# Moving shared-expert blocks from the end of an attention and expert kernel to the stretch ahead of the expert jobs

## What was changed

Four half-blocks of quarter 1 (gate and up are the halves) go around the logits of the last tile and the token counts; the rest of quarter 1 and its down projection are interleaved otherwise with `place_tokens`. The gate and up matmuls of the first four blocks of quarter 2 (`AHEAD = 4`), with their silu, copy and product, move from behind the jobs to ahead of them. The wait for the jobs' expert numbers stands at the first job's load instead of ahead of the loop, and the first four gathers stand on GpSimd behind two of the four moved products. In short:

```diff
@@ TensorE, last step of the attention pipeline
+                hidden_next(s - 7, 0, [0])
                 router_logits(s - 7)
+                hidden_next(s - 7, 0, [1])
+                hidden_next(s - 7, 1, [0])
@@ TensorE, lists
             count_tokens()
+            shared_hidden(1, 1, [1])
             shared_out(0)
-            for t in range(NT):
-                if t % 2 == 0:
-                    shared_hidden(1, t // 4, [t // 2 % 2])
-                place_tokens(t)
-            for m in range(4, SM):
-                shared_hidden(1, m)
-            shared_out(1)
-            pe.wait_ge(experts_done, 1)
+            place_tokens(0)
+            place_tokens(1)
+            shared_hidden(1, 2)
...
+            shared_hidden(1, 5)
+            place_tokens(6)
...
+            shared_hidden(EARLY, 0)
+            place_tokens(12)
+            place_tokens(13)
+            shared_hidden(EARLY, 1)
+            place_tokens(14)
+            place_tokens(15)
+            for m in range(2, AHEAD):
+                shared_hidden(EARLY, m)
+            pe.wait_ge(s_silu_done, EARLY * SM + AHEAD)
+            pe.wait_ge(s_up_done, EARLY * SM + AHEAD)
             pe.wait_ge(tokens_done, 2)
             pe.wait_ge(w_e_in, 32)
             for s in range(NJ + 3):
                 job_step(...)
             for q in late:
-                for m in range(1, SM):
+                for m in range(AHEAD + 1 if q == EARLY else 1, SM):
                     shared_hidden(q, m)
@@ TensorE, last job steps
-                    shared_hidden(EARLY, 0)
+                    shared_hidden(EARLY, AHEAD)
@@ GpSimd
+            for m in range(2):
+                shared_mult(EARLY, m)
             pool.wait_ge(tokens_done, 2)
             for s in range(4):
                 gather_job(s)
+            for m in range(2, AHEAD):
+                shared_mult(EARLY, m)
...
             for q in late:
-                for m in range(SM):
+                for m in range(AHEAD if q == EARLY else 0, SM):
                     shared_mult(q, m)
```

More of the change, by code:

```diff
@@ L54 @@
 RESULTS = 4
+AHEAD = 4
 CODE_BITS = 14
@@ L596, in _ @@
                 copy_oT(s - 4)
-            act.wait_ge(logits_done, NT)
-            act.activation(shared_th[:, :], logits[:, :, E], ACT.Tanh, scale=0.5).then_inc(gate_th_done, 1)
             def job_step(i, u, parts):
@@ L614, in job_step, with keep_shared @@
                     act.copy(ys[(u + 1) % 4][:, :], bank[6 + (u + 1) % 2][:, 0:D]).then_inc(ye_done, 1)
-            for q in range(EARLY):
-                if q > 0:
-                    for m in range(SM):
[L619 to L629, removed]
+            def keep_shared(q, t):
+                n = q * SHARED_T + t
+                act.wait_ge(s_y_ready, n + 1)
+                act.activation(acc[:, n, :], bank[6 + t % 2][:, 0:D], ACT.Copy, scale=shared_gate[:, n:n + 1]).then_inc(s_y_done, 1)
+            silu_shared(1, 0)
+            copy_shared(1, 0)
+            act.wait_ge(logits_done, NT)
+            act.activation(shared_th[:, :], logits[:, :, E], ACT.Tanh, scale=0.5).then_inc(gate_th_done, 1)
+            silu_shared(1, 1)
+            copy_shared(1, 1)
+            act.wait_ge(gates_done, 1)
+            for t in range(SHARED_T):
+                keep_shared(0, t)
+            for m in range(2, SM):
+                silu_shared(1, m)
+                copy_shared(1, m)
+            act.wait_ge(gap_done, 1)
+            act.activation(weight_e[:, :, :], gap[:, :, :], ACT.Exp).then_inc(exp_done, 1)
+            for t in range(SHARED_T):
+                keep_shared(1, t)
+            for m in range(AHEAD):
+                silu_shared(EARLY, m)
+                copy_shared(EARLY, m)
             run_jobs(act, job_step)
             for q in late:
-                for m in range(SM):
+                for m in range(AHEAD if q == EARLY else 0, SM):
                     silu_shared(q, m)
@@ L1404, in hidden_fill, with hidden_next @@
                 shared_hidden(0, i // 2, [i % 2])
+            def hidden_next(k, m, halves):
+                if not live(k, LAST):
+                    return
+                pe.wait_ge(h2T_done, LAST)
+                shared_hidden(1, m, halves)
             for s in range(NT + 8):
@@ L1491, in load_expert @@
             def load_expert(job):
+                if job == 0:
+                    pe.wait_ge(experts_done, 1)
                 experts[job] = pe.value_load(job_expert[0:1, job:job + 1], min_val=0, max_val=E - 1)
@@ L1532, in _ @@
             count_tokens()
+            shared_hidden(1, 1, [1])
             shared_out(0)
-            for t in range(NT):
-                if t % 2 == 0:
-                    shared_hidden(1, t // 4, [t // 2 % 2])
-                place_tokens(t)
-            for m in range(4, SM):
-                shared_hidden(1, m)
-            shared_out(1)
-            pe.wait_ge(experts_done, 1)
+            place_tokens(0)
+            place_tokens(1)
+            shared_hidden(1, 2)
+            place_tokens(2)
+            place_tokens(3)
+            shared_hidden(1, 3)
+            place_tokens(4)
+            shared_hidden(1, 4)
+            place_tokens(5)
+            shared_hidden(1, 5)
+            place_tokens(6)
+            pe.wait_ge(s_hid_done, 2 * SM - 1)
+            for t in range(2):
+                y_bank_free(1, t)
+                shared_down(1, t)
+                place_tokens(7 + t)
+            pe.wait_ge(s_hid_done, 2 * SM)
+            for t in range(2):
+                shared_down_tail(1, t)
+            place_tokens(9)
+            for t in range(2, SHARED_T):
+                y_bank_free(1, t)
+                shared_down(1, t)
+                place_tokens(8 + t)
+            for t in range(2, SHARED_T):
+                shared_down_tail(1, t)
+            shared_hidden(EARLY, 0)
[8 more added lines that the diff above has]
+            pe.wait_ge(s_up_done, EARLY * SM + AHEAD)
             pe.wait_ge(tokens_done, 2)
```

## What the kernel has to compute

```
router_logits = x @ gate_w.T
topk_w, topk_idx = top_k(softmax(router_logits), 4);  topk_w /= topk_w.sum(-1)
shared = silu_mul(x @ shared_gate_up.T, 704) @ shared_down.T
shared = shared * sigmoid(x @ shared_gate_vec.T)
for each expert e:  sparse += silu_mul(x @ w_gu[e].T, 176) @ w_d[e].T * combine[:, e]
x = x + gb * (shared + sparse)
```

## Baseline

| | |
|---|---|
| median of 3 runs | 524.43 us (521.86 to 524.61) |
| profiled execution | 521.71 us, span 519.9 us |
| TensorE matmul | 491.4 us busy (95%) |
| VectorE | 307.3 us busy (59%) |
| ScalarE | 209.1 us busy (40%) |
| GpSimd | 320.8 us busy (62%) |
| granted TensorE clock, mean | 0.997 |

### One profiled run, no edit

One profiled execution on the slowest core, in us unless ns is written; L12 is line 12 of the kernel. 1 busy time (PEld: TensorE's weight loads), 2 busy tenths in 40 slices (PEclk: granted clock), 3 DMA queues, 4 the chain that ended last, 5 costly groups with the idle time before them and its releaser, 6 DMA issues.

```text
span 519.9 us, 9720 instructions
## 1 busy us (share of the span) xinstructions
PE 491.4 (95%) x2778; PEld 323.7 (62%) x2778; DVE 307.3 (59%) x872; ACT 209.1 (40%) x552; POOL 320.8 (62%) x326
## 2 busy tenths in 40 slices
PE   4998999999999887997999999999999999999996
PEld 3454666666666444743677777777777767745645
DVE  1489999899899534999022222223222222279996
ACT  2355566556564243152233334343433333324030
POOL 2337988788786465022467777777777777666140
PEclk9999999999999999999999999999999999999999
DMA  9992000000000002720133333333333333339811
GB/s 273 363 376 92 1 23 12 21 11 13 21 11 22 12 10 63 135 48 0 42 91 103 103 104 105 103 100 103 104 102 104 106 106 99 94 106 351 299 35 61
DMA packets 36214, 51.06 MB, mean 98 GB/s; under 512 B 6523, under 2 KB 29963, under 8 KB 36043
## 3 DMA queue, kind: packets, MB, share of 16 engines
q1 hardware_dynamic: 26651, 27.12, 17.0%
q0 software_dynamic: 7584, 20.72, 12.9%
q10 hardware_dynamic: 1936, 2.65, 1.6%
HBM read 35.93 MB, written 14.55 MB: 97 GB/s over the span
## 4 chain that ended last, share of the span: by engine, by line
PE 44%; POOL 24%; issue 15%; DVE 13%; DMA 2%; ACT 1%; SPq 0%; DVEq 0%; POOLq 0%
POOL xg L747 11%; PE score_bank L1393 11%; POOL y_rows L752 11%; PE x_bank L1214 5%; PE v_bank L1228 4%; DVE row_hot L1059 3%; PE o_bank L1283 2%; PE y_bank L1344 2%; DVE blk_hot L1060 2%; PE score_bank L1257 2%; PE o_bank L1460 2%; PE y_bank L1460 2%; DVE probs_all L869 2%; PE y_bank L1375 1%; PE o_bank L1280 1%
## 5 line engine op out<-in xcount | busy, mean ns | idle before, releaser
L1087 DVE TENSOR_TENSOR hid<-sg,score_bank 128x176 f32<-128x176 f32 x79 | 26.7, 338 | 154.2 <-ACT sg L610 154.2
L1510 PE MATMUL score_bank<-w_gu,xeT 128*128 x316 | 106.7, 460 | 0.7 <-ACT xeT L606 0.7
L752 POOL DMA_INDIRECT y_rows<-ys,choice_of x79 | 78.0, 988 | 30.0 <-issue 21.6
L747 POOL DMA_INDIRECT xg<-h_rows,token_of x79 | 76.7, 971 | 29.0 <-issue 23.2
L1393 PE MATMUL score_bank<-h2T,ws_gu 128*128 128x512 f32 x160 | 73.1, 598 | 1.7 <-DVE probs_all L869 1.7
L719 POOL TENSOR_TENSOR s_hid<-s_silu,s_up 128x512 f32<-128x512 f32 (+1 forms) x24 | 35.1, 1469 | 63.2 <-ACT s_up L552 48.0
L1510 PEld LDWEIGHTS score_bank<-w_gu,xeT 128*128 128x128 f32 x316 | 53.8, 190 | 17.7 <-issue 0.9
L686 POOL TENSOR_TENSOR rms<-ss_eps,half_neg 128x16 f32<-128x16 f32 x16 | 46.6, 2910 | 20.5 <-DVE ss_eps L908 20.3
L1393 PEld LDWEIGHTS score_bank<-h2T,ws_gu 128*128 128x128 f32 x160 | 29.1, 190 | 31.4 <-issue 31.2
L610 ACT ACTIVATE sg<-score_bank 128x176 f32<-128x176 f32 x79 | 25.1, 317 | 57.8 <-PE score_bank L1510 57.8
L1528 PE MATMUL o_bank<-w_d,hidT 88*128 x160 | 41.2, 379 | 0.0
(11 more groups left out here) (192 smaller groups left out, 908.7 us busy)
## 6 DMA issues: line engine op xcount, KB each, us to landing
w_gu<-y_rows SPq DMA_DIRECT2D x16, 512.0 KB, 5.9
w_gu<-in_expert_gu SPq DMA_DIRECT2D x1, 5632.0 KB
w_d<-in_expert_d SPq DMA_DIRECT2D x1, 2816.0 KB
h_rows<-h SPq DMA_DIRECT2D x16, 128.0 KB, 1.7
out_rows<-result SPq DMA_DIRECT2D x16, 128.0 KB, 1.7
x_all<-in_x SPq DMA_DIRECT2D x2, 640.0 KB, 9.4
ws_gu<-in_shared_gu SPq DMA_DIRECT2D x2, 640.0 KB, 8.9
xg<-h_rows,token_of POOLq DMA_INDIRECT x79, 2.8
```

The lines of the kernel that those rows point to most:

```text
L747: pool.indirect_dma_start(xg[s % 4][:, :], None, h2_rows, bass.IndirectOffsetOnAxis(ap=token_of[:, s:s + 1], axis=0)).then_inc(gathered[s ...
L752: pool.indirect_dma_start(y_rows, bass.IndirectOffsetOnAxis(ap=choice_of[:, s:s + 1], axis=0), ys[s % 4][:, :], None).then_inc(y_stored[s ...
L1510: last = pe.matmul(bank[2 + (u + 1) % 2][:, 0:2 * I_E], xeT[(u + 1) % 2][:, k, :], w_gu_flat[:, bass.ds(e * (KC * 2 * I_E) + k * 2 * I_E, ...
```

## Expected

TensorE looked like the bound, with VectorE a second one in the tail that becomes the bound there. Jobs 8 us later minus a 5.5 us shorter tail gave +2.5 us, 527 us, range 522.5 to 531.

## Measured

The edit hardly moved the run time (+0.44%).

The changed kernel took 526.05 us (median of 20 runs, 523.61 to 526.54), the kernel before 523.52 us in the same comparison (20 runs). The ratio is 1.0044, 95% interval 1.0029 to 1.0059: about 2.3 us slower. The profiled execution took 525.39 us.

A forecast was written before the change was run, and what follows sets the result against it.

The forecast's parts named there:

- +2.5 us: Whole kernel: jobs starting 8 us later minus a tail shorter by 5.5 us, giving 527 us.
- the change of bound in the tail: Tail: TensorE's work shrinks by 13.9 us, VectorE's by about 5.5 us, so VectorE becomes the bound.
- The largest of the three chances, 0.49: Whole kernel: chance 0.49 that the change makes it slower by over 0.5%.
- the middle case with 0.36: Whole kernel: chance 0.36 that the time stays within 0.5% of before.
- the jobs start 8 us later: Ahead of the jobs: 13.9 us of blocks, less 7.1 us idle, plus about 2 us remaining gaps, less about 1 us clock.
- 2 us of idle time left on TensorE: Ahead of the jobs: about 2 us of gaps stay, at the handover to the down projection and to the first job.
- 1 us back from the clock: Ahead of the jobs: continuous work gives back about 1 us of the lowered clock, 0.97 in this stretch.
- kept it at 201.5 us: Job stage: length stays 201.5 us, since nothing in a job changes and gathers issued sooner meet no waiting TensorE.
- 4 us of disturbance by GpSimd's products: Tail: four products leave; additions take 1.48 instead of 0.48 us where a product runs, so VectorE gains about 4 us.
- the additions start when the jobs end: Tail: VectorE's additions start only when the jobs end, so its tail shrinks by about 5.5 us.
- The strongest way to the other side: No gap ahead of the jobs and VectorE's tail some 8 us shorter: about 522 us; faster by over 0.5% had chance 0.15.

## Review

### Why the prediction was right, and where its terms were off

**The main cause.** The change moves 13.9 us of TensorE work out of a tail in which VectorE waits only 1.55 us for TensorE, into a stretch ahead of the jobs that TensorE fills. The list stage, from the last transposition of `h` to the first job, became 6.0 us longer (54.7 to 60.7) and the job stage 1.3 us (201.2 to 202.5), while the tail became only 5.2 us shorter (61.2 to 56.0): 6.0 + 1.3 - 5.2 = 2.1 us, beside 2.3 us from the ratio 1.0044. The forecast was 527 us with +2.5 us; measured were 526.05 us.

The direction was right, and so was the change of bound in the tail. That the sum came so near is in part luck: the lists cost 2.0 us less than forecast and the jobs 1.3 us more, and the tail gave back 0.3 us less. The largest of the three chances, 0.49, also went to more than 0.5% slower; measured were 0.44%, just inside the middle case with 0.36.

**What the blocks ahead of the jobs cost.** The prediction let the jobs start 8 us later, with 2 us of idle time left on TensorE ahead of them and 1 us back from the clock. They started 6.0 us later. The idle time there was 1.65 us, near the forecast; TensorE's own work is where the term was too high. It came to 58.65 us, 2.4 us less than the 47.16 us of before with 13.9 us on top. Some 1.5 us of that is the clock, which in the kernel before fell to 0.68 of full speed between 205 and 210 us, behind a 1.52 us wait: the fifteen counting matmuls took 1.56 us there and 1.01 us in the changed kernel, and the first ten of the down projection 3.30 and 2.32 us. With the gaps filled the whole stretch is at 1.00.

The parts run alone show that the gaps are the point. With quarter 1's new places alone the kernel took 522.72 us, not resolved from the 523.93 us of before: the list stage was 2.8 us shorter, but a 5.92 us wait for the first gathered rows opened. With the four blocks alone, in the old order, it took 532.07 us, and the list stage was 15.0 us longer. Together they would give 15.0 - 2.8 = 12.2 us if each were independent; the blocks filled that wait, which leaves about 6.

**The first two blocks and the last two.** This is what the sum hid. With two blocks ahead the kernel took 517.71 us, 1.1% below the kernel before (ratio 0.9858 to 0.9922). The first two lie in the wait for the gathered rows: beside the kernel with quarter 1's new places and no block ahead the lists are 1.8 us longer, the jobs 2.0 us shorter and the tail 4.3 us shorter. Blocks three and four add 7.1 us to the lists and 0.8 us to the jobs, and take 0.8 us from the tail. All of the loss, and more, comes with those two. The kernel with two blocks also has the last four `place_tokens` ahead of them; with four blocks TensorE is idle for only 1.65 us ahead of the jobs, so that order cannot account for the 7.1 us.

**The job stage.** The prediction kept it at 201.5 us, with gathers issued sooner that meet no waiting TensorE; it grew by 1.3 us. The loss does not arise at its start: counted from the first job, the 3rd to the 50th job of the changed kernel reach VectorE's `hidT` copy within 0.01 us of their times before. From the 53rd on they fall behind, by 1.64 us at the 73rd and by 1.25 us at the last. What paces the stage there is GpSimd's queue. A gather and a scatter took it 2.57 us per job (0.97 and 1.00 us, with 0.30 us behind each) without a wait, and TensorE 2.49 us per job, so that TensorE used up the rows gathered in advance and then met the queue: 162.9 us into the stage it waits 0.78 us for gathered rows. In the changed kernel the queue was behind: its first gather was issued 4.8 us ahead of the first job instead of 8.7, the two later products (2.49 us) stood among the gathers, and the first scatter came 8.87 us after the first job began (273.97 - 265.10) instead of 7.58 (265.08 - 257.50), 1.29 us later. The other kernels agree: the first scatter came 0.25 us later than before with two blocks ahead, 2.44 us later with quarter 1's new places alone and 0.26 us sooner with the four blocks alone, and the job stage was 0.45 and 2.46 us longer and 0.34 us shorter. The prediction had no term for the queue.

**The tail.** The prediction had VectorE as the second bound, and a tail shorter by the 1.55 us wait for TensorE and 4 us of disturbance by GpSimd's products: 5.5 us, measured 5.2. That the bound changed hands was tested by leaving half of VectorE's additions out: before the change this moved the ratio to 0.9997 (0.9976 to 1.0019), no difference; in the changed kernel it brought about 2 us (ratio to before from 1.0044 to 1.0003). Inside the term two parts were off and cancelled: VectorE's busy time fell by 5.7 us, not by 4, and a new wait of 2.05 us appeared, for the store of an earlier result to free its buffer. Up to the end of quarter 2, where the four products had stood, VectorE's work fell by 3.6 us, near the 4 us; the other 2.1 us came in quarter 3, where the products are the same in both kernels but lengthened two additions to about 1.5 us and no longer four.

**What holds the start of VectorE's tail.** The prediction let the additions start when the jobs end and gave no length for what lies between. Two things of nearly the same length do: 7.8 us of opening work on VectorE, and the reading back of the jobs' rows. With that work moved ahead of the jobs VectorE waited 8.01 us for the rows, and the first addition started 0.6 us sooner, counted from the last job. The kernel took 522.32 us, about 3 us less than with the change as it is. The tail in its trace shrank by 2.1 us, not by 7.8; 1.1 us of these 2.1 is a shorter wait for a result's store, 0.96 us instead of 2.05.

The strongest way to the other side was no gap ahead of the jobs and 8 us less tail, because the products also held up VectorE's long opening operations. The gaps nearly closed, but the second half did not hold: the two long multiplications took 4.42 us in both tails, and 4.42 us as well where no product ran. Only the sums behind them were held up (3.42 us, and 2.47 us without a product), and by the same in both tails, since the remaining products meet them too.

### What to carry to other kernels

A filler is free only as long as it lies in a wait that the trace shows, and only what the far side can use comes back: here 7 us of blocks nearly fitted into a 5.92 us wait for gathered rows, and the next 7 us moved the start of everything behind them. Before work is taken off an engine in a last stage, read the second engine of that stage; at 56.4 and 56.5 us busy of 58.7 there was little to win. Then size the move by trying fewer blocks, since the gain is not proportional to their number. And look for a queue that runs without a wait: TensorE was busy for 200.1 of 201.5 us of the job stage, yet the stage's length followed the start of GpSimd's scatters.

### What the runs showed of the hardware

GpSimd's products and VectorE's instructions with two SBUF operands held each other up. A 128x512 and a 128x256 product took 8.17 us beside VectorE's long multiplications and 2.07 us when those had moved away, while the multiplications took 4.42 us in both places; the sums behind them took 3.42 us beside a product and 2.47 without; and an addition of 0.48 us takes 1.48 us where it meets a product that began just before it (475.04 and 474.91 us in the kernel before). The Trainium skill, "SBUF — State Buffer", section "Who interferes with whom", says that a VectorE instruction with two SBUF inputs contends with a GpSimd instruction that reads SBUF, that the ports they share are an exclusive lock, and that the order of issue decides which of the two blocks. The traces agree in both directions, with the numbers above. TensorE's wait in the changed kernel's tail that follows from it shows no cost there: none of VectorE's waits in that tail is for TensorE.

TensorE's granted clock fell behind that wait. After the 3.59 us for those products it was 0.50 in the changed kernel's tail, the lower level of 1.2 GHz, and ten matmuls took 4.61 us instead of the 2.32 us of the kernel before:

```profile
474.00:476.00 2.00, 0.42 (x1) 0.00 (x0) 2.00 (x2) 0.00 (x0) 2.00 (x1) 1.00 0.79 254
476.00:478.00 2.00, 0.00 (x0) 0.02 (x1) 1.97 (x2) 0.05 (x1) 2.00 (x2) 0.71 1.09 378
478.00:480.00 2.00, 1.99 (x5) 1.64 (x6) 1.97 (x3) 1.03 (x2) 1.53 (x1) 0.50 1.10 349
```

The columns are those of the first view; the last three are granted clock, DMA share and GB/s. Behind the 1.65 us gap near the end of the attention part the granted clock was 0.50 between 174 and 176 us in the traced execution of the changed kernel, where the next four matmuls took 3.40 us, and 1.00 in that of the kernel before, where they took 1.95 us, though the work up to there is the same.
